# A macaron block on eight cores: clearing, adding u and the order of the work changed

## What was changed

ScalarE clears the whole of `t_mat` in eight pieces, and the DMA copy of one half over the other is gone. ScalarE no longer warms its Exp table first; such a warming now stands last on its list. For tiles 0 and 1, u with an additional column for the epsilon is multiplied by the identity into the projection's PSUM slot ahead of the projection; ScalarE squares and VectorE normalises straight from PSUM, and VectorE adds y to the residual (`add_first`) where GpSimd did. The square that VectorE took of tile 1 is ScalarE's. TensorE gets products of ones (`keep_warm`) in several places. The SyncE queue places the state inputs, the impulse and the taps first and q last. The order of the work is changed on every compute engine; the diff below is cut to its core.

```diff
-ZERO_PIECES = 4
+ZERO_PIECES = 8
...
-        u_sb, y_sb, sq = sb("u_sb", [P, TILES, D]), sb("y_sb", [P, TILES, D + 1]), sb("sq", [P, TILES, D + 1])
+        u_sb, y_sb, sq = sb("u_sb", [P, TILES, D + 1]), sb("y_sb", [P, TILES, D + 1]), sb("sq", [P, TILES, D + 1])
...
-            return {1: ps_v, 3: ps_x1}.get(p, ps_proj)
+            return {1: ps_v, 2: bank[0][:, 0, :], 3: ps_x1}.get(p, ps_proj)
...
-            def fill_taps():
-                sp.wait_ge(t_zeroed, ZERO_PIECES)
-                sp.dma_start(t_mat[:, C // 2:C, :], t_mat[:, 0:C // 2, :]).then_inc(t_filled, 16)
...
-            for h in range(2):
-                for q in range(QUADS):
-                    place_q(h, q)
-            fill_taps()
             for q in range(QUADS):
                 place_v(q)
             store_impulse()
             for q in range(QUADS):
                 place_taps(q)
+            for h in range(2):
+                for q in range(QUADS):
+                    place_q(h, q)
...
+            def add_u(t):
...
+                pe.wait_ge(u_ready, t + 1)
+                pe.matmul(proj_slot(t)[:, 0:D + 1], ident[:], u_sb[:, t, :], start=True, stop=False,
+                          skip_group_check=True)
...
-                    last = pe.matmul(proj_slot(p)[:, t * P:(t + 1) * P], yx[:, at], wo, start=True, stop=True)
+                    last = pe.matmul(proj_slot(p)[:, t * P:(t + 1) * P], yx[:, at], wo, start=p >= T4, stop=True,
+                                     skip_group_check=True)
...
             spread_poles()
+            keep_warm(ps_x2, 5)
             ffn_transpose(0)
+            keep_warm(ps_x2, 3)
             total(0)
+            keep_warm(ps_x2, 7)
             total(1)
             ffn_up(0, 0)
             ffn_transpose(1)
             ffn_up(0, 1)
+            keep_warm(ps_x2, 7)
             down_first(0, 0)
...
             carried(1)
+            add_u(0)
+            add_u(1)
+            keep_warm(ps_x1, 3)
             project_out(0)
+            keep_warm(ps_x1, 1)
             project_out(1)
             project_out(2)
+            keep_warm(ps_x1, 11)
             z_transpose(0)
             z_transpose(1)
...
-            warm_table(0, ACT.Exp)
             clear_taps(0)
             clear_taps(1)
             clear_taps(2)
             clear_taps(3)
+            clear_taps(4)
             decays()
             q_powers()
-            v_powers()
+            clear_taps(5)
+            clear_taps(6)
             weight_sum(0)
             ffn_split_hi(0)
+            v_powers()
+            clear_taps(7)
             weight_sum(1)
...
             turn_y(0)
             turn_y(1)
             gate_y(0)
+            turn_y(2)
             gate_y(1)
-            turn_y(2)
-            sum_y(0)
-            sum_y(1)
             gate_y(2)
-            square(1)
             turn_y(3)
+            add_first(0)
             turn_y(4)
             sum_y(2)
             z_norm(0)
...
+            signs_w2()
             pool.memset(brow[:], 0.0).then_inc(brow_zeroed, 1)
-            signs_w2()
+            q_low()
             bias_second()
             bias_first()
             inverse_root(FFN1, 2)
             inverse_root(FFN1, 3)
-            q_low()
```

More of the change, by code:

```diff
@@ L194, in macaron_core @@
             sem("squared"), sem("z_rstd"))
-        (z_normed, z_T, z_hi, z_lo, xy_done, l12_mm, g1_done, glu_done, l3_mm, mixed) = (
-            sem("z_normed"), sem("z_T"), sem("z_hi"), sem("z_lo"), sem("xy_done"), sem("l12_mm"),
+        (z_normed, z_T, z_hi, z_lo, xy_done, xy_first, l12_mm, g1_done, glu_done, l3_mm, mixed) = (
+            sem("z_normed"), sem("z_T"), sem("z_hi"), sem("z_lo"), sem("xy_done"), sem("xy_first"), sem("l12_mm"),
             sem("g1_done"), sem("glu_done"), sem("l3_mm"), sem("mixed"))
@@ L323, in place_taps @@
                 if q == 0:
-                    sp.wait_ge(t_filled, 16)
+                    sp.wait_ge(t_zeroed, ZERO_PIECES)
                     sp.wait_ge(impulse_stored, 16)
@@ L552, in carried @@
                     last.then_inc(conv_mm, 1)
+            def add_u(t):
+                if t == 0:
+                    pe.wait_ge(ident_ready, 1)
+                    pe.wait_ge(eps_ready, 1)
+                    pe.wait_ge(x2_stored, NB)
+                else:
+                    pe.wait_ge(v_copied, NB)
+                pe.wait_ge(u_ready, t + 1)
+                pe.matmul(proj_slot(t)[:, 0:D + 1], ident[:], u_sb[:, t, :], start=True, stop=False,
+                          skip_group_check=True)
             def project_out(p):
@@ L557, in project_out @@
                     pe.wait_ge(mlp_w_ready, 1)
-                elif p % 2 == 0:
-                    pe.wait_ge(y_sum, p - 1)
+                elif p == T4:
+                    pe.wait_ge(scanned, 1)
+                elif p == PIECES - 1:
+                    pe.wait_ge(z_normed, 1)
+                    pe.wait_ge(xy_first, 1)
                 tiles = y_piece(p)
@@ L578, in gate_up @@
                     pe.wait_ge(glu_done, j - 2)
+                elif j == 0:
+                    pe.wait_ge(xy_first, T4)
                 elif j == 1:
-                    pe.wait_ge(y_sum, 4)
+                    pe.wait_ge(y_sum, 2)
                 for part, m in enumerate((f, NG + f)):
@@ L592, in gate_down @@
                 else:
-                    pe.wait_ge(y_sum, PIECES)
+                    pe.wait_ge(y_sum, PIECES - T4)
                 for t in range(T4):
@@ L616, in _ @@
             ffn_up(2, 0)
+            ffn_transpose(3)
             ffn_up(2, 1)
-            ffn_transpose(3)
             down_first(1, 0)
@@ L630, in _ @@
             mix_transpose(0)
+            down_first(3, 0)
             down_last(3, 0)
@@ L633, in _ @@
             down_last(3, 1)
+            v_hi(0)
             mix_transpose(1)
-            v_hi(0)
             v_lo(0)
@@ L676, in _ @@
             gate_up(1, 1)
+            gate_up(1, 2)
             z_transpose(3)
             gate_down(0)
-            gate_up(1, 2)
+            gate_up(2, 0)
             z_transpose(4)
-            gate_up(2, 0)
             gate_up(2, 1)
             gate_down(1)
-            ffn_transpose(4)
             gate_up(2, 2)
@@ L688, in _ @@
             gate_up(3, 2)
+            ffn_transpose(4)
             gate_down(2)
+            ffn_up(4, 0)
             ffn_transpose(5)
-            ffn_up(4, 0)
             ffn_up(4, 1)
             gate_down(3)
-            ffn_transpose(6)
             ffn_up(5, 0)
             ffn_up(5, 1)
+            ffn_transpose(6)
             down2_wide(4, 0)
             down2_split(4, 0, 0)
-            ffn_up(6, 0)
-            ffn_up(6, 1)
             down2_split(4, 0, 1)
@@ L704, in _ @@
             down2_split(4, 1, 0)
+            ffn_up(6, 0)
+            ffn_up(6, 1)
             down2_split(4, 1, 1)
+            down2_wide(5, 0)
+            down2_split(4, 1, 2)
             ffn_transpose(7)
-            down2_split(4, 1, 2)
-            down2_wide(5, 0)
             down2_split(5, 0, 0)
@@ L738, in clear_taps @@
             def clear_taps(piece):
-                at = slice(piece * C // 2 // ZERO_PIECES, (piece + 1) * C // 2 // ZERO_PIECES)
+                at = slice(piece * C // ZERO_PIECES, (piece + 1) * C // ZERO_PIECES)
                 act.activation(t_mat[:, at, :].rearrange("p n t -> p (n t)"),
-                               ones_f[:, 0:1].to_broadcast([P, C // 2 // ZERO_PIECES * P]), ACT.Copy,
+                               ones_f[:, 0:1].to_broadcast([P, C // ZERO_PIECES * P]), ACT.Copy,
                                scale=0.0).then_inc(t_zeroed, 1)
@@ L820, in input_norm @@
                 act.wait_ge(ln_shift_ready, 1)
-                act.activation(u_sb[:, t, :], xres[:, t, :], ACT.Identity, bias=ln_shift[:, t:t + 1],
+                act.activation(u_sb[:, t, 0:D], xres[:, t, :], ACT.Identity, bias=ln_shift[:, t:t + 1],
                                scale=r_ln[:, t:t + 1]).then_inc(u_ready, 1)
@@ L830, in square @@
                 act.wait_ge(eps_ready, 1)
-                act.wait_ge(y_sum, t + 1 if t < T4 else t // T4 + T4)
-                act.activation(sq[:, t, :], y_sb[:, t, :], ACT.Square, scale=D ** -0.5,
+                if t < T4:
+                    act.wait_ge(proj_mm, t + 1)
+                else:
+                    act.wait_ge(y_sum, t // T4)
+                act.activation(sq[:, t, :], proj_slot(t)[:, 0:D + 1] if t < T4 else y_sb[:, t, :], ACT.Square, scale=D ** -0.5,
                                accum_out=z_ss[:, t:t + 1]).then_inc(squared, 1)
@@ L864, in _ @@
             ffn_gelu(0, 0)
+            ffn_gelu(0, 1)
             ffn_split_hi(1)
-            ffn_gelu(0, 1)
             ffn_gelu(0, 2)
-            warm_table(3, ACT.Gelu)
             ffn_gelu(0, 3)
             ffn_gelu(1, 0)
+            ffn_split_hi(2)
             ffn_gelu(1, 1)
-            ffn_split_hi(2)
             ffn_gelu(1, 2)
@@ L875, in _ @@
             ffn_gelu(2, 0)
```

(126 more changed lines are left out.)

17 lines of the change are left out of this document (5 added, 12 removed).

## The program it belongs to

```python
x = x + 0.5 * ffn(layernorm(x))
x = x + mixer(layernorm(x))
x = x + 0.5 * ffn(layernorm(x))

def ffn(x):      # ternary(w) = clip(round(w / mean|w|), -1, 1)
    h = gelu_exact(x @ ternary(W1).T + b1)            # 128 -> 512
    return h @ ternary(W2).T + b2                     # 512 -> 128

def mixer(u):
    z = rmsnorm(u, pre_norm_w) @ in_proj_w.T          # 128 -> 384
    x2, x1, v = split(causal_conv3(z) + short_b)
    h[t] = sum_s residues[s] * exp(log_poles[s] * t)  # long filter, 16 poles a channel
    xv = x1 * v
    y = (causal_conv(xv, h) + xv * D_skip) * x2
    y = y @ out_proj_w.T + u
    zm = rmsnorm(y, post_norm_w)
    return y + (gelu_tanh(zm @ l1_w.T) * (zm @ l2_w.T)) @ l3_w.T   # 128 -> 336 -> 128
```

## The kernel as it stood

| | before |
|---|---|
| time, median of 2 runs | 82.13 us (81.84 to 82.42) |
| time of the profiled execution | 81.44 us |
| its span, on the slowest core | 79.7 us (cores 77.8 to 79.7) |
| mean granted clock, cores 0, 1, 2 | 0.978, 0.955, 0.936 |
| spans of cores 0, 1, 2 | 77.8, 78.4, 79.6 us |
| busy TensorE, VectorE, ScalarE, GpSimd | 87%, 76%, 59%, 56% of the span |
| `t_mat<-t_mat` DMA, 1024 KB, issue to landing | 7.1 us |
| four pieces of clearing on ScalarE, together | 2.17 us, from 2.72 us |

### Profiler output for the unedited kernel

The page is one execution under the profiler, slowest core; times in us unless marked ns, Lnnn a source line. Parts: engine busy times, 40 slices in busy tenths (PEclk is TensorE's granted clock), DMA queues, the critical chain, the costliest instruction groups (busy, mean ns, idle before and its releaser), DMA issues. The chain is left out here.

```text
span 79.7 us, 2073 instructions; the slowest of 8 cores (77.8 to 79.7 us)
## 1 busy us (share of the span) xinstructions
PE 69.1 (87%) x741; PEld 60.9 (76%) x741; DVE 60.6 (76%) x193; ACT 47.4 (59%) x124; POOL 44.5 (56%) x67
## 2 busy tenths in 40 slices
PE   3983487999999999999999359999999998997980
PEld 2603354799999988997997249999999997796970
DVE  5928958549978878577797997357989977999660
ACT  3976958270949269899950133386263549949700
POOL 6678497896569968997000033609330306995900
PEclk9999999999999999999999975559999999999999
DMA  1589895002259724088000000000000000001212
GB/s 12 103 274 187 171 314 219 0 0 53 50 165 374 91 29 62 5 133 133 1 8 0 0 12 0 0 0 0 0 8 4 0 0 0 0 0 62 73 62 74
DMA packets 12822, 5.34 MB, mean 67 GB/s; under 512 B 11014, under 2 KB 11912, under 8 KB 12684
## 3 DMA queue, kind: packets, MB, share of 16 engines
q1 hardware_dynamic: 12804, 5.20, 27.2%
q10 hardware_dynamic: 8, 0.01, 0.2%
HBM read 3.07 MB, written 0.56 MB: 46 GB/s over the span
## 5 line engine op out<-in xcount | busy, mean ns | idle before, releaser
L1370 POOL TENSOR_TENSOR rstd<-mv,mhalf 128x2 f32<-128x2 f32 x12 | 8.7, 723 | 12.9 <-DVE mv L986 12.9
L425 PE MATMUL bank<-w_wide,h 128*128 128x128 f32 x84 | 14.6, 315 | 0.0
L780 ACT ACTIVATE h<-banks,small_in 128x256 f32<-128x256 f32 x23 | 9.7, 476 | 6.0 <-PE banks L404 5.9
L425 PEld LDWEIGHTS bank<-w_wide,h 128*128 128x128 f32 x84 | 12.5, 218 | 0.3
L1381 POOL TENSOR_TENSOR r_z<-z_ss,mhalf 128x2 f32<-128x2 f32 x4 | 2.9, 722 | 13.7 <-DVE sq L1167 9.0
L992 DVE TENSOR_SCALAR xn<-xres,mv,rstd 128x128 f32<-128x128 f32 x16 | 7.4, 501 | 2.3 <-POOL rstd L1370 2.3
L403 PE MATMUL banks<-xnT_hi,w 128*128 128x256 f16 x24 | 7.1, 324 | 0.6 <-DVE xnT_lo L1008 0.6
L583 PE MATMUL bank<-zT_hi,l_hi 128*112 128x256 f16 x24 | 7.3, 304 | 0.0
L584 PE MATMUL bank<-zT_lo,l_hi 128*112 128x256 f16 x24 | 7.3, 303 | 0.0
L585 PE MATMUL bank<-zT_hi,l_lo 128*112 128x256 f16 x24 | 7.2, 302 | 0.0
L848 ACT ACTIVATE g<-bank 112x256 f32<-112x256 f32 x12 | 4.6, 384 | 4.3 <-PE bank L585 4.3
(11 more groups left out here) (164 smaller groups left out, 212.9 us busy)
## 6 DMA issues: line engine op xcount, KB each, us to landing
t_mat<-t_mat SPq DMA_DIRECT2D x1, 1024.0 KB, 7.1
mlpw<-mlp_w SPq DMA_DIRECT2D x1, 592.0 KB, 8.9
mixw<-mix_w SPq DMA_DIRECT2D x1, 576.0 KB, 7.8
t_mat<-impulse_dram SPq DMA_DIRECT2D x4, 128.0 KB, 3.6
out<-xres SPq DMA_DIRECT2D x3, 128.0 KB, 1.9
xres<-x SPq DMA_DIRECT2D x2, 128.0 KB, 3.1
w_raw<-w1t SPq DMA_DIRECT2D x1, 256.0 KB, 4.3
w_raw<-w2t SPq DMA_DIRECT2D x1, 256.0 KB, 4.0
```

The costliest lines, as they stand in the source:

```text
L425: mm = pe.matmul(o, h32[:, n % 2, f, cut], w2_wide[:, f, :], start=False, stop=last and f == fs[-1])
L780: act.activation(h32[:, n % 2, f, :], ps, ACT.Gelu, bias=bias, scale=2.0).then_inc(gelu_done, 1)
L1370: pool.tensor_tensor(rstd[:, which, span(i)], mv[:, which, span(i), 1], mhalf[:, span(i)], ALU.pow)\
```

## A guess before measuring

TensorE was taken to set the pace, at either clock level, behind the convolution, and to be nearly without idle time in the head up to 43.5 us. 2.3 + 0.5 - 1.0 - 0.1 = 1.7 us less: 82.13 to 80.4 us, range 78.7 to 82.2.

## On the chip

Change in run time: -5.4%.

| | before | after |
|---|---|---|
| time, median | 82.23 us of 10 runs (81.53 to 82.57) | 77.75 us of 11 runs (77.42 to 78.82) |
| ratio, 95% interval | | 0.946 (0.942 to 0.949) |
| the profiled execution, its slowest core's span | 81.44 us, 79.7 us | 78.01 us, 76.2 us |
| the other cores' spans | 77.8 to 79.6 us | 75.0 to 75.3 us |
| mean granted clock | 0.936 to 0.978 | 0.998 to 1.000 |

The kernel became 5.4% faster, about 4.5 us.

A forecast was written before the change was run, and what follows sets the result against it.

The forecast's parts named there:

- the two places: Passage from the convolution to the gated MLP, forecast to gain, and the head, forecast to lose.
- The passage behind the convolution: Convolution to gated MLP: products of ones and added u fill idle time, clock holds, 2.3 us less; shorter path, 0.5 us.
- the shorter path to the first inverse root: Behind the convolution: u enters inside the accumulation, so VectorE's 0.52 us sum leaves the path; net 0.5 us less.
- The head: Start of the kernel up to the convolution: late bias rows cost 1.0 us, more clearing 0.1 us at most.
- the later bias rows and the clearing: In the head: bias rows behind q's low part, 1.0 us more; four more clearing pieces, 0.1 us at most.
- The charge of 1.0 us for the bias rows: In the head: q's low part, 1.26 us, goes ahead of GpSimd's bias rows, delaying the first down product; 1.0 us more.
- "TensorE is then nearly without idle time": From the first down product to 43.5 us: TensorE nearly always busy, so the bias rows' delay is carried on; 1.0 us.
- "The lighter DMA queue gives nothing": DMA queue: no TensorE wait of note is on a DMA, so no gain.
- the rival: Behind the convolution the clock falls all the same and late bias rows stand alone: about 82.8 us; no separate chance given.

## Looking back

### Why the prediction was wrong in size

The main cause of the result is TensorE's rate: stretches at 1.2 GHz are gone in two places, in the head and behind the convolution. Taking the 37 added products of ones out of the new kernel brings the time from 77.75 back to 81.43 us (80.07 to 82.37 in four executions), against 82 us before; putting such products, 41 of them, into the old kernel together with the new clearing and DMA order gives 77.87 us, all of the gain. The prediction had the direction and one of the two places.

- **The passage behind the convolution: right in size, less so in cause.** The prediction took 2.3 us for a granted clock that no longer falls to 0.50, and 0.5 us for the shorter path to the first inverse root, 2.8 us in all. From the convolution's end to the last product into the gated MLP's first layer, the median core went from 19.35 to 16.51 us, 2.84 us shorter. The old kernel with ones and the new clearing and DMA order, whose clock holds, needs 17.38 us there. So about 2.0 us of it is the clock. Of the other 0.9 us only 0.2 us came from the shorter path, up to the layer's first product, and 0.7 us from the new order within the layer, for which the prediction had no term; that 2.3 and 0.5 add up to what was measured as 2.0 and 0.9 is partly luck. Nor was it the ones alone that held the clock. Without the 15 ones behind the convolution the stretch still took 16.5 us on five cores of eight, and without any added ones on seven of eight; the rest of the new kernel did it there, and which part of that is open. The ones hold the clock on the cores that remain. Taking these 15 out raised the time to 79.15 us.
- **The head: the step that failed.** The prediction said that the later bias rows and the clearing cost 1.1 us, which TensorE's dense stretch behind them carries to the end. The bias rows were 1.1 us late, and the convolution ended 1.0 us early. The sum took the head's rate as given and full, as the clock column's 1.00 has it. But the 256-column products of the old kernel stood 0.21 us apart, which is 1.2 GHz, and the half rate ended between 14.1 us on one core and 19.3 us on another, at 16.0 us on the median core. The products of ones were taken for fill only in the passage behind the convolution, and no term of the sum priced them in the head. With the head's ones taken out alone, the time rose from 77.75 to 80.36 us, and the half rate lasted to 19.0 us on the median core. An error of 2.1 us in the sum lies here.
- **The charge of 1.0 us for the bias rows: true only at half rate.** Without any added ones the first down product came 1.3 us and the convolution's end 1.1 us later than in the old kernel; the later dense work also got its full rate later, at 18.2 against 16.0 us on the median core. With the ones in, it does not hold. With the low part of q moved back, the first down product came 1.23 us earlier on one core, and the second block's, at 17.92 against 17.95 us, did not; the time was 77.91 us, no gain. "TensorE is then nearly without idle time" was read from a timeline whose first part, up to 14 to 19 us, ran at half rate. At full rate TensorE is ahead of GpSimd's list there, and it is GpSimd's state inputs, through VectorE's first residual, that set the next start.
- **"The lighter DMA queue gives nothing": wrong once TensorE is faster.** In the old kernel the taps landed 0.1 to 2.1 us before TensorE's Toeplitz products, and only one core waited for them, 0.47 us. With ones alone in the old kernel, three cores waited 1.90, 2.08 and 0.74 us for them and took 77.3 to 77.6 us, against 75.2 to 76.0 us of the other five. With the new clearing and queue order added, no core waited, and the time was 77.87 us. So the queue is what lets the head's gain reach the end on every core; what it is worth in the old kernel without ones was not tried.
- **The clearing and the rival.** ScalarE's additional pieces were to cost 0.1 us at most. The first up product came 0.46 us later on the median core (10.06 against 9.60 us), but it came at 10.07 us too with ones alone in the old kernel, without the additional pieces, so their price is not shown; the first down product waited for the bias rows in any case, on seven of eight cores. The strongest way to the other side, a clock that falls all the same, did not happen in the whole change; it happened in part, on three cores of eight, when its ones behind the convolution were left out. (The late rows with the clock's gain gone give 82.7 us by the prediction's own terms, where it has 82.8.)

The last stretch, from there to TensorE's last product, became 0.5 us longer; the prediction had no term for it. It takes 14.1 us on every core of each kernel with the old orders and 14.6 us on every core of each with the new ones, with or without ones of either place. So it belongs to the new orders; which of them is not shown.

These stretches make 3.4 us on the median core, and the slowest core and the time of the profiled executions gained as much (81.44 to 78.01 us). The medians of the times differ by 4.5 us, as the profiled execution of the old kernel lay 0.8 us below its median, and that of the new one 0.3 us above. In 14 other executions of the old kernel the median core took 78.7 to 80.3 us, in the profiled one 78.5 us; where that time went is not shown, as no trace of them was kept.

### What to carry to other kernels

Read TensorE's rate from the starts of equal products, stretch by stretch, before any delay is priced: a clock column of 1.00 may hold no record at all. Where dense work starts after a stretch of waits, products on constants in the waits can buy the full rate for it, worth 2.6 us here in the head. They are not always free: at half rate, seven of them held back the product behind them by up to 1.4 us on one core, with the low part of q moved back. Then look for what was only just in time at the old rate, by comparing when each transfer lands with its first use: the taps' DMA here, for which one core then waited 2.08 us.

### What the runs showed of the hardware

- The granted clock of the profile has a blind spot. The mean clock of a core reads 1.000 in an execution in which its products stood 0.21 us apart up to 18.4 us (the new kernel without ones, core 0); that core's trace holds no clock record at all. Where there are records, the column reads 1.00 ahead of the first one, and the first one stands where the pitch changes: at 19.34 us on core 4 of the old kernel, whose products go from 0.21 to 0.11 us apart at 19.2 to 19.4 us. "TensorE: Matmul & The Clock Gate" of the Trainium skill, section "Seeing it yourself", warns that such clock events have been seen to be unreliable; the traces here agree.
- The full rate comes at different times on the cores of one execution. In the new kernel, core 4 had it at 11.15 us, while on core 6 the products of 12.5 to 13.0 us were still 0.21 us apart. In the old one, core 0 had it from about 15.2 and core 4 from about 19.3 us. The same page, section "What's actually happening", says that the throttled state is the default and that activity releases it; the heads of the old and the new kernel, which differ in the added products, agree.
- The length of a fall differs from core to core of one execution: in the old kernel the mean clock was 0.936 on one core and 0.978 on another, with spans of 79.6 and 77.8 us. From the convolution's end to the last product into the gated MLP's first layer its cores took 18.5 to 20.4 us; with the clock held, all cores of one kernel take the same time there within 0.02 us (16.5 us in the new kernel).
- Half rate cost little in the Toeplitz products, which have 32 columns. With ones alone in the old kernel two cores ran nearly all 96 of them at 0.50, in 2.53 us from the first start to the last; the other six needed 2.38 us.
